# Attention rounds of a graph network: two VectorE operands move from SBUF to PSUM

## What was changed

VectorE copies the row of numbers 0 to 127 into PSUM once per layer, into the bank that also takes the turned logits, and the comparison reads it there. ScalarE takes the exponentials twice: the 8 that weigh the rows go to a free piece of PSUM bank 5, and all 16 go to their old place in SBUF as before. The multiplication reads the copy in PSUM. Three waits are new: ScalarE writes the exponentials only when the multiplication before is done; the turning of the logits waits for that multiplication, where it waited for an earlier reading of the bank; and TensorE's additions also wait for the second exponential.

```diff
-        logits_ps, maxima_ps = ps[:, 6, 0:P], ps[:, 6, P:2 * P]
+        logits_ps, maxima_ps, iota_ps = ps[:, 6, 0:P], ps[:, 6, P:2 * P], ps[:, 6, 3 * P:4 * P]
+        ex_ps = ps[:, 5, 3 * P:4 * P].rearrange("p (s h) -> p s h", h=HEADS)
...
                     r.less_max.wait(act, i * 2 + 2)
+                    if not first:
+                        r.weighed.wait(act, i)
                     now = msg[:, b % 2, :, HEADS + D:]
-                    act.activation(now, now, ACT.Exp).then_inc(r.exped.sem, 1)
+                    act.activation(ex_ps, msg[:, b % 2, :, HEADS + D:2 * HEADS + D], ACT.Exp).then_inc(r.exped.sem, 1)
+                    r.exped.wait(act, i + 1)
+                    act.activation(now, now, ACT.Exp).then_inc(r.shares.sem, 1)
...
                     r.src_part.wait(pe, i + 1)
-                    if not (isinstance(i, int) and i == 0):
-                        r.maxed.wait(pe, i)
+                    if isinstance(i, int) and i == 0:
+                        r.turned.wait(pe, 1)
+                    else:
+                        r.weighed.wait(pe, i)
                     pe.transpose(logits_ps, src_part, ident[:]).then_inc(r.logits_T.sem, 1)
...
                         r.weighed.wait(pe, i + 1)
+                        r.shares.wait(pe, i + 1)
...
+                then(v.tensor_copy(iota_ps, iota[:]))
                 turn_hot(r, 0, 0, 0, 1)
...
-                    v.tensor_tensor(edge_hot[:, a], iota[:].unsqueeze(1).broadcast_to([P, RUN, P]),
+                    v.tensor_tensor(edge_hot[:, a], iota_ps.unsqueeze(1).broadcast_to([P, RUN, P]),
                                     node_sum[:, bass.ds(i * RUN, RUN)].unsqueeze(2).broadcast_to([P, RUN, P]), ALU.is_equal)                     .then_inc(r.hot.sem, 1)
                     r.exped.wait(v, i + 1)
                     v.tensor_tensor(msg[:, a, :, HEADS:HEADS + D].rearrange("p s (h c) -> p s h c", c=C),
                                     ring[:, b, :, 0:D].rearrange("p s (h c) -> p s h c", c=C),
-                                    ex.unsqueeze(3).broadcast_to([P, RUN, HEADS, C]), ALU.mult).then_inc(r.weighed.sem, 1)
+                                    ex_ps.unsqueeze(3).broadcast_to([P, RUN, HEADS, C]), ALU.mult).then_inc(r.weighed.sem, 1)
```

More of the change, by code:

```diff
@@ L328, in __init__ @@
                     self.weighed = signal("weighed", ITERS * m)
+                    self.shares = signal("shares", ITERS * m)
                     self.ends_kept = signal("ends_kept", ITERS * m)
```

## The program it belongs to

```python
def gat_layer(x, src, dst, W, a_src, a_dst, b):
    h = (x @ W).reshape(N, H, C)                       # 3125 x 8 heads x 8
    alpha_s = jnp.einsum('nhc,hc->nh', h, a_src)
    alpha_d = jnp.einsum('nhc,hc->nh', h, a_dst)
    e = jax.nn.leaky_relu(alpha_s[src] + alpha_d[dst], NEG_SLOPE)
    m = jax.ops.segment_max(e, dst, num_segments=N)
    ex = jnp.exp(e - m[dst])
    denom = jax.ops.segment_sum(ex, dst, num_segments=N)
    alpha = ex / (denom[dst] + 1e-16)
    out = jax.ops.segment_sum(h[src] * alpha[:, :, None], dst, num_segments=N)
    return out.reshape(N, H * C) + b
```

## The kernel as it stood

| what | value |
|---|---|
| median of three runs | 4658.98 us (4656.03 to 4659.88) |
| the profiled execution's own time | 4661.26 us |
| its span | 4659.5 us |
| busy: GpSimd (POOL) | 2832.1 us, 61% |
| busy: TensorE (PE) | 2426.1 us, 52% |
| busy: VectorE (DVE) | 1723.2 us, 37% |
| busy: ScalarE (ACT) | 309.1 us, 7% |
| chain that ended last, by engine | POOL 57%, issue 20%, PE 13%, DVE 7% |
| L1272, the comparison | 78 times, mean 2284 ns |
| indirect gathers of the attention layers (L555) | 1248 |

### Profiler output for the unedited kernel

One profiled execution on the slowest core, in us unless ns is written; L12 is line 12 of the kernel. 1 busy time (PEld: TensorE's weight loads), 2 busy tenths in 40 slices (PEclk: granted clock), 3 DMA queues, 4 the chain that ended last, 5 costly groups with the idle time before them and its releaser, 6 DMA issues.

```text
span 4659.5 us, 50468 instructions
## 1 busy us (share of the span) xinstructions
PE 2426.1 (52%) x13025; PEld 2097.9 (45%) x13026; DVE 1723.2 (37%) x4084; ACT 309.1 (7%) x871; POOL 2832.1 (61%) x2839
## 2 busy tenths in 40 slices
PE   4586665466665466664854447833343333433334
PEld 2476564355653456562444444433333333333333
DVE  5553333233333333336465566422223111322225
ACT  0000000000000000003400002300000000000000
POOL 0567772677771777751077771277775777577770
PEclk7555555555555555556955557855555555555555
DMA  1122220222221222223922224711111111111110
GB/s 29 37 62 52 50 50 17 60 53 51 53 41 34 51 52 52 50 48 139 347 63 51 50 48 184 274 26 26 26 25 25 26 26 26 25 26 26 26 26 9
DMA packets 192065, 273.33 MB, mean 59 GB/s; under 512 B 106161, under 2 KB 107721, under 8 KB 179493
## 3 DMA queue, kind: packets, MB, share of 16 engines
q0 software_dynamic: 90368, 97.84, 12.6%
q1 hardware_dynamic: 101625, 174.55, 11.2%
HBM read 161.45 MB, written 110.73 MB: 58 GB/s over the span
## 4 chain that ended last, share of the span: by engine, by line
POOL 57%; issue 20%; PE 13%; DVE 7%; DMA 2%; POOLq 0%; ACT 0%; SPq 0%; DVEq 0%; ACTq 0%
POOL ring L571 31%; POOL ring L555 26%; PE ps L973 6%; PE ps L927 1%; PE ps L832 1%; PE ps L761 1%; PE ps L751 1%; DVE onehot L1160 0%; DMA gat_nodes<-ends_table 0%; PE ps L870 0%; PE ps L894 0%; PE ps L796 0%; DMA gat_table<-gat_nodes 0%; DMA ring<-gat_table,idx_now 0%; DMA x_table<-x 0%
## 5 line engine op out<-in xcount | busy, mean ns | idle before, releaser
L555 POOL DMA_INDIRECT ring<-gat_table,idx_now x1248 | 1310.5, 1050 | 640.4 <-issue 379.1
L927 PE MATMUL ps<-ring,onehot 128*128 x3328 | 761.1, 424 | 1232.7 <-DMA ring<-x_table,idx_now 659.2
L927 PEld LDWEIGHTS ps<-ring,onehot 128*128 128x128 f32 x3328 | 724.8, 331 | 1271.7 <-issue 1271.7
L571 POOL DMA_INDIRECT ring<-rel_table,idx_now x782 | 748.8, 958 | 602.2 <-ACT idx_now L696 364.8
L571 POOL DMA_INDIRECT ring<-x_table,idx_now x782 | 739.9, 946 | 321.4 <-issue 237.7
L870 PE MATMUL ps<-arena 128*128 128x80 f32 x2496 | 857.4, 447 | 53.8 <-issue 52.4
L870 PEld LDWEIGHTS ps<-arena 128*128 128x128 f32 x2496 | 681.2, 333 | 62.7 <-issue 62.7
L872 PEld LDWEIGHTS ps<-pick_ends,arena 128*88 128x88 f32 x2496 | 516.4, 267 | 0.0
L872 PE MATMUL ps<-pick_ends,arena 128*88 (+1 forms) x2496 | 467.1, 258 | 0.0
L1154 DVE TENSOR_SCALAR onehot<-iota,node_of,count 128x128 f32<-128x128 f32 x832 | 223.6, 371 | 401.6 <-PE ps L927 393.9
L845 PE MATMUL ps<-ident,arena 128*128 128x128 f32 x78 | 37.0, 475 | 537.2 <-ACT arena L664 537.2
(11 more groups left out here) (264 smaller groups left out, 1931.3 us busy)
## 6 DMA issues: line engine op xcount, KB each, us to landing
arena<-node_rows SPq DMA_DIRECT2D x208, 256.0 KB, 3.3
rel_table<-arena SPq DMA_DIRECT2D x48, 1056.0 KB, 4.0
rel_table<-arena SPq DMA_DIRECT2D x48, 1024.0 KB, 3.9
ring<-gat_table,idx_now POOLq DMA_INDIRECT x1248, 2.5
ring<-rel_table,idx_now POOLq DMA_INDIRECT x782, 2.5
ring<-x_table,idx_now POOLq DMA_INDIRECT x782, 2.4
arena<-in_L_gnn_W SPq DMA_DIRECT2D x4, 1040.0 KB, 8.8
gat_nodes<-ends_table SPq DMA_DIRECT2D x3, 1000.0 KB, 5.6
```

What stands on the lines that cost most here:

```text
L555: pool.indirect_dma_start(out=ring[:, b, k, :], out_offset=None, in_=gat_table, in_offset=bass.IndirectOffsetOnAxis(ap=idx_now[:, 2 * b + ...
L571: pool.indirect_dma_start(out=rows[:, b * HALF + k, :], out_offset=None, in_=table, in_offset=bass.IndirectOffsetOnAxis(ap=idx_now[:, b, k ...
L927: ins = pe.matmul(flat[:, bass.ds(to[k], D)], onehot[:, q, k, :], rows_flat[:, bass.ds(row[k], D)], start=False, stop=False, skip_group_ch ...
```

## A guess before measuring

GpSimd's gathers were taken to bound the kernel where the change acts. 4659 - 111 for removed stalls + 1 for added work = 4549 us; with a few small delays perhaps gone too, the forecast was 4547 us, between 4530 and 4572.

## Measured

Change in run time: -2.4%.

| | before | after |
|---|---|---|
| median | 4659.43 us (4 runs) | 4547.62 us (4545.70 to 4550.93, 4 runs) |
| ratio to before | | 0.9761, 95% interval 0.9744 to 0.9777 |
| span of the profiled execution | 4659.5 us | 4549.1 us |
| GpSimd busy | 2832.1 us | 2719.1 us |
| VectorE busy | 1723.2 us | 1723.0 us |

The kernel became 111.8 us faster. Before the experiments, the trace already says where the time came from. The multiplication's rows, after and before, are from the groups of VectorE.

A forecast was written before the change was run, and what follows sets the result against it.

The forecast's parts named there:

- gathers and the gaps between them: In a window of an attention layer, GpSimd's gathers and their gaps were claimed to be the whole chain of waits.
- ScalarE's wait for the last landing: In the attention layers, ScalarE's 5.94 us wait for the last gather was claimed to leave the compute side slack every iteration.
- one gather of 2.42 us: One of each iteration's 16 gathers, normally 0.94 us, was claimed to stall while VectorE's comparison reads both inputs from SBUF.
- a reduce of PSUM: The VectorE reduce at 624.09, reading only PSUM, ran beside a gather that took 1.03 us, only 0.09 us more.
- open step: Mixed-memory comparison was assumed to let gathers through; if it still held them, 4667 us; slower by over 0.2%: 0.03.
- 75 holds of 1.48 us: Gather stalls removed in the attention layers, none in a layer's last iteration: 3 x 25 = 75 stalls, 111 us.
- The 26 us: Remaining gather loss, claimed to belong to smaller operations on SBUF that stay after the change.
- its 137 us: Loss of all 1248 gathers above 0.94 us each, 137 us, taken as the bound on the gain.
- it would catch the next gather: The multiplication was claimed to catch the next gather unless one of its inputs is in PSUM; no separate size given.
- 0.1 us more: Perhaps 0.1 us added to each VectorE operation with PSUM, claimed to fall into the 5.94 us of slack.
- the 1 us at the layers' starts and ends: Cost of the added work outside the slack, at the layers' starts and ends: about 1 us.
- The 2 us that the forecast lies below its own sum: The terms gave 4549 us, the forecast was 4547 us, as a few of the small delays may go too.

## Afterwards

### Why the prediction was right

**Main cause.** In the attention layers GpSimd's indirect gathers set the pace, and VectorE's long comparison, 2.28 us with both its inputs in SBUF, held one gather in nearly every iteration until it ended. Before the change 74 gathers were held so and lost 115.3 us together; after it the comparison holds none, and the kernel is 111.8 us faster (4659.43 to 4547.62 us). With only the comparison moved to PSUM it took 4569.62 us; with everything of the change but that, 4660.98 us.

**What bounds the kernel there.** The prediction said gathers and the gaps between them, and that ScalarE's wait for the last landing was slack. It holds: the three layers' stretches of gathers shrank from 601.9, 561.9 and 560.8 us to 563.8, 523.8 and 522.7 us, 114.3 us in all, while TensorE and VectorE did the same work. The wait for the landing is shorter (4.53 us in the iteration looked at, was 5.94) but still there, and from 500 to 600 us of the kernel after, the chain of waits is still gathers (75.7%) and the gaps between them (24.6%). So the compute side did not become the new limit.

**What removes the hold.** The prediction read the hold from one gather of 2.42 us that ended 0.82 us after the comparison, and it took from a reduce of PSUM, beside which a gather took 1.03 us, that reading PSUM lets gathers through. A comparison with one input in each memory was its open step. It was confirmed from both sides: with the row of numbers in PSUM, or with the node numbers in PSUM and the row of numbers in SBUF (4546.81 us), the gathers pass. By the Trainium skill, page "SBUF — State Buffer", section "Who interferes with whom", a VectorE instruction with two SBUF inputs contends with a GpSimd instruction that reads SBUF, and one with at most one SBUF input does not, outside the two-port modes. This case agrees for the two f32 operations: with both inputs in SBUF the comparison held 74 gathers and, once it let them through, the multiplication held 71; with either input of the comparison in PSUM it held none. The same section reports a probe in which a tensor-tensor operation did not stall transfers issued by GpSimd. The 74 gathers held here, which take their row numbers from SBUF, were stalled by 1.56 us each, and the measurement decides.

**The size.** 75 holds of 1.48 us, 111 us, was the term. It was 74 holds of 1.56 us, 115.3 us. The 1.48 us of the gather read from the timeline is the commonest hold: 40 of the 74 met the comparison 0.80 us after its start, as that one did. But 25 met it after 0.38 or 0.47 us and took 2.75 to 2.85 us, and nine met it later. The 26 us that the prediction left for smaller holds were 17 us, and they remain (17.0 us before, 17.3 after). The rest of its 137 us is not a hold at all: an undisturbed gather takes 0.944 us, and 1248 times the missing 0.004 us are 5 us.

**The multiplication.** The prediction said that, left in SBUF, it would catch the next gather. In the kernel before it caught none, as the comparison had put the gathers out of its way. With the comparison alone in PSUM it held 71 gathers for 22.9 us, and the kernel was 22.0 us slower than with both. So the second half of the change is worth 22 us, but only behind the first.

**What was added.** The second exponential, the three waits and the copies cost nothing that can be measured: with all of them but without the moved comparison the ratio to the kernel before was 1.0006 (0.9996 to 1.0016). Two allowances of the prediction were wrong without effect. PSUM does not make the VectorE operations longer: the comparison took 2283 ns (was 2284) and the multiplication 1209 ns (was 1217), where 0.1 us more had been allowed for each. And the 1 us at the layers' starts and ends is not there: from the last gather of one layer to the first of the next, 107.1 and 106.4 us pass as before, to within 0.1 us.

**What was chance.** The forecast of 4547 us is closer than its terms were. The stretches of gathers shrank by 3 us more than the 111 us of the term, and in the two profiled executions 3.9 us came on top outside them: 0.9 us before the first gather and 3.0 us behind the last attention layer's gathers, in parts that the change does not touch. The first gather began anywhere between 120.1 and 127.8 us in the six traces, so no cause is needed for differences of that size. The 2 us that the forecast lies below its own sum, for small delays that might go, were not found. The mechanism is shown; the agreement to 1 us is chance.

### What to carry to other kernels

When GpSimd's gathers set the pace, look for gathers that take longer than their usual time and see which VectorE operation ends just before they do; if it has two inputs in SBUF, moving either one to PSUM takes the hold away (here 90 us for the comparison alone). Move the operation that runs right behind it too, since the gathers that are let through come into it next. Where PSUM has no room for the long operation's input, cutting that operation into two instructions recovers part of the gain (66 of 112 us here), since a waiting gather gets in between them. The multiplication behind it read PSUM in that run, though. In its trace the multiplication is running 0.12 us after the start of 59 gathers, which is where a gather is held, with 60 us of it left in all. By this estimate most of the 66 us could be lost again with both inputs of the multiplication in SBUF, which no run tried.

### What the runs showed of the hardware

- A hold lasts to the end of one VectorE instruction: held gathers ended 0.81 to 0.83 us after it, behind the whole comparison, behind one half of it and behind the multiplication alike.
- Only a gather's early part is open to it. A gather that began 0.03 us before the comparison took 0.95 us and was let through, and the one behind it paid instead (1.89 us). With the comparison cut in two, one that began 0.03 us after the first half did passed as well (0.95 us), and the next, about 0.09 us into the second half, was held (1.96 us). So an operation does not hold every gather whose point 0.12 us after the start falls into it: for the one that passed this point lay 0.15 us into the operation. What a hold costs thus depends on where in the operation the gather comes, and cutting the operation does not shorten every hold: 15 gathers still took over 1.8 us.
- The bf16 comparison with one constant per partition (L1154, 0.48 us), which has a single tensor input, still holds gathers: the one at 622.18 took 1.16 us and ended 0.82 us after it. The constant lies in SBUF too, and no run moved it or the tensor, so counting inputs in SBUF is shown for the two f32 operations alone.
- That a gather waits to read its row numbers would fit the f32 operations, but no run changed where a gather reads them, so that stays open.
